# Reordered instructions in the first layer of a two-layer kernel: feed-forward products, splits, a reciprocal and the last additions of TensorE

### Which function is being tuned?

```python
h = norm(xn) * ln_g + ln_b
qw = exp((query @ Wqa.T + bqa) / 16); qw = qw / cumsum(qw)
pooled_query = cumsum(qw * query)
mixed_keys = pooled_query * keys
kw = exp((mixed_keys @ Wka.T + bka) / 16); kw = kw / cumsum(kw)
attention = cumsum(kw * mixed_keys) * values
ffn = (silu(xn @ gate.T) * (xn @ up.T)) @ down.T       # 688 hidden features
x = x + attention + ffn
```

### What does the change do?

Five places, all in the first layer, and only the order of instructions. On VectorE, `product(1)` goes ahead of the cumulative sum `pool_up(0, 0, 0)` and `product(2)` ahead of `pool_up(0, 0, 1)`; the two `split_low` of the second half go ahead of `reciprocal(1, 0, 0)`; the statistics of the first half go ahead of `product(11)`. On ScalarE, `hidden_high(10)` goes ahead of `silu_of(11)`. On TensorE, `add_attention(1)` goes between the last two `down_chunk`.

```diff
@@ TensorE
         down_chunk(2 * C0 - 2)
-        down_chunk(2 * C0 - 1)
         pe.wait_ge(attn_ok, NU)
         add_attention(1)
+        down_chunk(2 * C0 - 1)
@@ ScalarE
         for g in range(2 * C0):
-            if g + 1 < 2 * C0:
+            if g + 1 < 2 * C0 - 1:
                 silu_of(g + 1)
             hidden_high(g)
+            if g + 1 == 2 * C0 - 1:
+                silu_of(g + 1)
@@ VectorE
             sum_up(0, 1, c)
+        product(1)
         pool_up(0, 0, 0)
-        product(1)
         reciprocal(0, 1, 0)
+        product(2)
         pool_up(0, 0, 1)
         for c in range(KD):
             times_pooled(WK, 0, c, mixed_ok)
-        product(2)
         reciprocal(0, 1, 1)
@@
             times_pooled(WK, 1, c, mixed_ok)
-        reciprocal(1, 0, 0)
         for c in range(KD):
             split_low(1, 1, c)
+        reciprocal(1, 0, 0)
         product(5)
@@
         dve.wait_ge(x1_ok, TT // 2)
+        statistics(0, rows_ok)
         product(11)
-        statistics(0, rows_ok)
         dve.wait_ge(rows_ok, TT)
```

### What does the profiler show before the change?

One profiled execution on the slowest core, in us unless ns is written; L12 is line 12 of the kernel. 1 busy time (PEld: TensorE's weight loads), 2 busy tenths in 40 slices (PEclk: granted clock), 3 DMA queues, 4 the chain that ended last, 5 costly groups with the idle time before them and its releaser, 6 DMA issues.

```text
span 349.2 us, 5498 instructions; the slowest of 8 cores (343.0 to 349.2 us)
## 1 busy us (share of the span) xinstructions
PE 307.7 (88%) x1994; PEld 203.3 (58%) x1995; DVE 258.3 (74%) x409; ACT 185.0 (53%) x333; POOL 132.6 (38%) x120
## 2 busy tenths in 40 slices
PE   0856997896997999876999899999999999999995
PEld 0314664575776887775887787878773433333333
DVE  1899768989969699755938777777769999993013
ACT  2679466141352722233835533333368777977981
POOL 6000000699526475536847889664420000000000
PEclk9999699998999999989989999999999999999999
DMA  6953900089000000006649997200000000000001
GB/s 93 232 127 105 303 21 0 2 233 257 16 2 0 0 1 3 0 0 157 231 154 182 140 142 126 44 2 0 0 6 0 7 0 1 4 3 2 0 2 60
DMA packets 18756, 23.19 MB, mean 66 GB/s; under 512 B 3738, under 2 KB 14586, under 8 KB 18730
## 3 DMA queue, kind: packets, MB, share of 16 engines
q1 hardware_dynamic: 18730, 22.84, 28.6%
HBM read 18.46 MB, written 4.28 MB: 65 GB/s over the span
## 4 chain that ended last, share of the span: by engine, by line
PE 42%; DVE 6%; ACT 3%; DMA 2%; issue 2%; SPq 0%; ACTq 0%; DVEq 0%
PE ps L1649 9%; PE ps L1627 8%; PE ps L53 3%; PE ps L1546 3%; PE ps L55 3%; PE ps L54 3%; PE ps L1638 3%; DMA region<-in_b_o 2%; PE ps L1591 2%; PE ps L1595 2%; PE ps L1593 2%; ACT parts L1826 1%; DVE x_sb L2059 1%; DVE half_max L1938 1%; PE ps L1606 1%
## 5 line engine op out<-in xcount | busy, mean ns | idle before, releaser
L1826 ACT ACTIVATE parts<-ps 128x512 f32<-128x512 f32 x128 | 65.8, 608 | 11.6 <-PE ps L1627 11.3
L2028 DVE TENSOR_REDUCE half_max<-ps 128x1 f32<-128x512 f32 x86 | 53.2, 683 | 3.1 <-PE ps L1638 2.5
L1938 DVE TENSOR_REDUCE half_max<-ps 128x1 f32<-128x512 f32 x42 | 28.9, 689 | 15.5 <-PE ps L1546 15.5
L439 POOL TENSOR_TENSOR stage<-stage 128x512 f32<-128x512 f32 x8 | 13.9, 1758 | 61.9 <-DVE stage L889 61.9
L1649 PE MATMUL ps<-parts,v_sb 128*32 128x512 f32 x256 | 34.1, 604 | 0.4 <-ACT parts L1826 0.4
L492 PE MATMUL ps<-mask,table 128*32 128x464 bf16 (+2 forms) x432 | 26.2, 387 | 7.1 <-DVE mask L827 7.0
L827 DVE TENSOR_SCALAR mask<-region,entry 128x1856 bf16<-128x1856 bf16 (+2 forms) x36 | 26.5, 782 | 0.4 <-PE ps L492 0.2
L900 DVE RECIPROCAL stage<-stage 128x512 f32<-128x512 f32 x8 | 26.7, 3342 | 0.0
L53 PE MATMUL ps<-xt_hi,gu_hi 128*128 128x512 f32 (+2 forms) x56 | 24.3, 434 | 0.0
L1441 POOL TENSOR_TENSOR hid_parts<-qkv,hid_parts 128x512 fp32r<-128x512 f32 (+2 forms) x14 | 18.9, 1352 | 12.2 <-ACT hid_parts L1819 12.2
L1463 POOL TENSOR_TENSOR m_parts<-neg_max,zeros 128x32 fp32r<-128x32 f32 (+1 forms) x4 | 0.9, 236 | 58.8 <-DVE neg_max L2023 58.8
(11 more groups left out here) (262 smaller groups left out, 810.4 us busy)
## 6 DMA issues: line engine op xcount, KB each, us to landing
k_stack<-k_parts SPq DMA_DIRECT2D x24, 128.0 KB, 6.3
k_parts<-parts SPq DMA_DIRECT2D x4, 512.0 KB, 5.5
region<-in_gate_w SPq DMA_DIRECT2D x2, 704.0 KB, 8.0
region<-in_up_w SPq DMA_DIRECT2D x2, 704.0 KB, 7.5
dn<-in_down_w SPq DMA_DIRECT2D x1, 1408.0 KB, 10.4
x_sb<-in_x SPq DMA_DIRECT2D x2, 512.0 KB, 9.3
q_parts<-parts SPq DMA_DIRECT2D x2, 512.0 KB, 3.3
region<-idx_rows SPq DMA_DIRECT2D x1, 976.0 KB, 6.9
```

What stands on the lines that cost most here:

```text
L1826: act.activation(prob_slot(t, j), ps[:, score_bank(HG * t + j), :], ACT.Exp, scale=1.0 / HD ** 0.5).then_inc(exp_ok, 1)
L1938: dve.tensor_reduce(half_max[:, u // HU, c:c + 1], misc, AX.X, ALU.max, negate=True).then_inc(first_reduced, 1)
L2028: dve.tensor_reduce(half_max[:, g % 2, c:c + 1], ps[:, bank_of("reduce", g * HU + u), :], AX.X, ALU.max, negate=True).then_inc(reduced, 1)
```

### How long did it take before?

| | |
|---|---|
| median of the runs | 350.67 us |
| profiled execution, its own time | 350.89 us |
| its span, slowest core (core 0) | 349.2 us |
| spans of the eight cores | 343.0 to 349.2 us |
| PE busy, whole span | 307.7 us (88%) |
| DVE busy | 258.3 us (74%) |
| ACT busy | 185.0 us (53%) |
| POOL busy | 132.6 us (38%) |

### What was predicted before the run?

The prediction took TensorE's last matmul before the first layer's barrier as the bound. Early products counted 0, low parts 2.1 us and the end 3.4 us, together 5.5 us, giving 345.2 us, range 342.6 to 348.2.

### Did it help?

The kernel now needs 1.2% less time.

The changed kernel took 346.04 us (median of five runs, 345.07 to 347.9) beside 350.67 us before; the ratio is 0.9884, with a 95% interval of 0.9834 to 0.9934. That is 4.6 us by the medians and 4.1 us by the ratio. (Runs far above the fastest of their kernel, such as the 362.82 us of before, and runs in which the cores of one die showed a lower granted clock are left out of every ratio here.) The profiled execution of after took 345.07 us; its slowest core was core 6, with a span of 343.3 us (343.0 to 349.2 us over the cores before, 340.9 to 343.3 us after).

A forecast was written before the change was run, and what follows sets the result against it.

The forecast's parts named there:

- What sets the end: End of first layer: TensorE is the last engine at its barrier, so only bringing forward its last matmul counts.
- The end: Last down chunks on TensorE: waits of 1.25 and 0.83 us go and slowed matmuls recover; 3.4 us in all.
- the clock part of the term: End of layer, without the waits: about 0.85 us back in the last down chunk, some 0.4 in the addition.
- The low parts: Second-half split ahead of the reciprocal: TensorE's 2.16 us wait goes, VectorE's addition to x comes earlier; 2.1 us gained.
- from there VectorE is busy, so the rest of the layer moves with it: After VectorE's addition to x: its 2.1 us earlier start carries through the rest of the layer.
- The early products: TensorE's 2.69 us wait for product(1) moves to product(3) and the first key projection's low parts; 0 or up to 1.2 us lost.
- The 6 us that the prediction named at worst: First key projection: the moved wait slows TensorE for 36 matmuls, up to 6 us; time ends near 353 us.
- The sum: Whole kernel: 2.1 us from the low parts plus 3.4 us at the end, 5.5 us, giving 345.2 us.
- The second layer: Behind the first layer's barrier: it follows unchanged, with no gain or loss of its own.

### Why the time fell, and where the prediction was right and wrong

The main cause of the 4.6 us (350.67 to 346.04 us) is the end of the first layer. With the three moves at the end made alone, the kernel ran at 0.986 of the time before (0.9805 to 0.9914), and the stretch from the first half's attention addition on TensorE to the second layer's first transpose shrank from 12.3 us, or 13.9 on three of the eight cores, to 9.8 us on all. With the early low parts alone it ran at 0.9953 (0.9922 to 0.9984). With the early products alone it was slower: 1.0068 (1.0032 to 1.0103). So the end alone brought as much as the whole change (0.9884, 0.9834 to 0.9934), and the other two parts together no gain that the runs show.

**What sets the end: right.** The prediction held that the layer ends with TensorE's last matmul and that only what brings it forward counts. With the moves at the end alone the second layer's first transpose came 2.5 us sooner after the attention addition on cores that had kept the full clock, and 4.1 us on the others. The room is now used up: after the change ScalarE's last instructions of the layer end at 149.63 us on the slowest core, TensorE's at about 149.6.

**The end, forecast at 3.4 us: right in kind, a little small on the slowest core.** It was read as two waits for low parts (1.25 and 0.83 us) and some 1.3 us from matmuls that ran slower behind them. The waits went only because both moves were made: with the addition put back behind the last down chunk TensorE waited 1.51 us there again and the stretch took 11.5 us; with the high part put back behind the silu it waited 1.25 us one chunk earlier and the stretch took 11.3 us. On the slowest core before, the stretch was 13.85 us, and 4.1 us of it went. The slower matmuls were TensorE at its lower clock. The windows view of that core before the change gives a granted clock of 0.53 in the two microseconds behind the second wait, close to the lower of the two levels, 1.2 and 2.4 GHz:

```profile
150.00:152.00 2.00, 2.00 (x10) 2.00 (x11) 1.26 (x6) 1.23 (x3) 0.00 (x0) 0.53 0.00 0
```

Core 1 of the same execution had the same waits (1.26 and 0.83 us) and kept the full clock; its stretch took 12.3 us. So the clock part of the term, 1.5 us, is there on some cores only, but the kernel's time is that of its slowest core. The Trainium skill, "TensorE: Matmul & The Clock Gate", section "What's actually happening", has it that the low clock is the default and that activity lifts it. The trace agrees as far as it goes: the clock fell behind idle stretches, and after the change, without a wait in this stretch, it was full there on all cores. In the changed kernel with the two products put back, four cores ran the beginning of this stretch at the lower level, behind a wait of 1.46 to 1.48 us just ahead of it; the other four, with the same wait, did not.

**The low parts, forecast at 2.1 us: right at the place, too large behind it.** With the low parts of the second half made ahead of the reciprocal, and nothing else, the second key projection lost its wait of 2.16 us, and the addition to x came 2.4 us earlier. On two cores before, the clock had also fallen behind that wait (0.72 from 113 to 119 us), which had cost them another 1.5 us; with the wait gone no core met this. The step that failed is "from there VectorE is busy, so the rest of the layer moves with it". The two cumulative sums behind the addition now ran while GpSimd subtracted a low part, and took 3.24 us in place of 2.46; 0.8 of the 2.4 us was given back. The remaining 1.6 us reached the second layer on the five cores that kept the full clock, and the ratio gives the same 1.6 us. On the other three TensorE's clock fell behind a wait that had grown from 0.9 to 1.46 us, and the second layer began 80.3 us after the first product, as late as on the latest cores before. In the full change the overlap was shorter, and 0.35 us was given back on the slowest core. The Trainium skill, "SBUF — State Buffer", section "Who interferes with whom", says that a VectorE instruction with two SBUF inputs contends with a GpSimd instruction that reads SBUF; the cumulative sum has two such inputs, and the trace agrees: 0.78 us more beside a GpSimd subtraction of 1.29 us.

**The early products, forecast at 0 or a loss of up to 1.2 us: that the wait would move was right, what it would be for was not, and the loss was counted as 0.** VectorE does the same work up to the third product, so the low parts for the first key projection came no earlier. But the prediction had TensorE waiting for these and for the fourth product. It waited 3.21 us ahead of a down chunk just before that projection, for the low part of the third hidden chunk, which ended on GpSimd at 94.37 us; its high part stands in ScalarE's list behind a split of the mixed keys (pooled queries times keys), and VectorE makes these no earlier than before. For the key projection itself TensorE waited only 0.34 us. A kernel with that high part further ahead was not run. On the slowest core after the change the clock then fell under the projection:

```profile
94.00:97.00 3.00, 2.19 (x13) 1.96 (x13) 3.00 (x4) 0.60 (x1) 1.90 (x2) 0.73 0.00 0
97.00:102.00 5.00, 5.00 (x18) 3.93 (x19) 2.80 (x3) 2.13 (x3) 1.30 (x1) 0.82 0.00 0
```

The granted clock was 0.73 and 0.82 there, and 0.50 to 0.73 from 94 to 97 us on all cores. In the kernel before it was 0.66 from 85 to 90 us on the slowest core, behind the wait of 2.69 us, and that cost nothing: cores with a fall there waited 0.2 us for the next product, cores without one 1.8 us, and the second half's mixed keys ended at the same time on all eight. After the change they ended 0.5 to 1.8 us later after `product(0)` than before, 0.8 on the median core, so the bound of 1.2 us was too low for one core. The 6 us that the prediction named at worst did not come: with the early products alone it was 2.6 us on the worst core. With the two products back in their old places, the changed kernel ran at 0.9835 of the time before (0.9786 to 0.9883), against 0.9884 (0.9834 to 0.9934) with them: the point is lower, but the intervals overlap. By the instants of the trace the second layer began 74.6 us after the first product with the two put back, on the four cores that kept the full clock at the end, and 76.2 us on the others; with them early it began at 74.8 to 75.1 us, on one core at 76.0. The early products lose 0.8 us on the median core and regain 0.4 because the later cumulative sums meet GpSimd less; which order is better is not settled.

**The sum.** On the slowest cores, counted from the first product to the second layer: 0.95 us lost by the products, 2.4 won by the low parts, 0.35 given back by the sums beside GpSimd, 4.1 won at the end: 5.2 us, where 5.5 was forecast. The terms missed by up to a microsecond each and their errors nearly cancelled, so that the total of 345.2 us lies this close to the measured 346.04 is in part luck. These 5.2 us are of one execution of each kernel; by the runs the change gained 4.1 to 4.6 us, and the three parts made alone add up to the same: 4.9 won at the end, 1.6 by the low parts, 2.4 lost by the products. The second layer, forecast as unchanged, takes 190.0 to 194.0 us on the cores before and 192.1 to 194.0 us after, with the same instructions: this spread of up to 4 us is about as large as the whole gain, and why a core falls where in it was not looked into.

### What carries over to other kernels?

A wait is worth taking away where nothing later on the other engines absorbs it: of the two waits of over 2 us on TensorE, going at the longer one moved it and cost 2.4 us, and taking away the shorter brought 1.6 us. Which is which was read from what VectorE did next; what the moved wait was for had to be read from the lists of ScalarE and GpSimd too. When several waits stand in a row at a barrier, look for independent work to fill the last one and bring forward the producer of the first; here the moves alone brought 0.8 and 1.1 us and both together 2.5. And ask of each wait that moves what runs right behind it, since on some cores TensorE's clock falls there.

### What was not expected of the hardware?

The fall of TensorE's clock differs between cores that run the same instructions with the same waits: behind 1.25 and 0.83 us of idle time three of eight cores ran the last matmuls of the layer at the lower level, and five did not. With the early products alone the slowest core met it at three places, though TensorE waited at most 3.22 us at a time among the chunks, and the kernel was 0.7% slower. A fall also costs nothing where TensorE would have waited anyway, as behind the wait of 2.69 us in the kernel before. And two cumulative sums on VectorE, 2.46 us where a GpSimd subtraction had ended ahead of them, took 2.81 us with 0.55 us of it beside them and 3.24 us with 0.99 us.
